# Moving slot 1's last sums and the spread of reciprocals to GpSimd, the output stores behind a stack load, and slot 0's first high halves to VectorE

### What is the reference?

```python
# layer 0: masked attention
scores = where(adj > 0, q @ k.T / sqrt(32), NEG)            # 8 heads
x = layernorm(x + (softmax(scores) @ v) @ Wo + bo)
# layer 1
x = layernorm(x + relu(((1 + eps) * x + adj @ x) @ W1 + b1) @ W2 + b2)
# layer 2
h = (epsilon * x + adj @ x) @ W1 + b1
x = layernorm(x + silu(rmsnorm(h) * w) @ W2 + b2)
# layer 3: L = I - normalised adj
pre = xn @ W_self + (L @ xn) @ W_neigh                      # xn: layernorm(x) * gamma + beta
x = layernorm(x + softplus(pre))                            # softplus = max(pre,0) + log(1 + exp(-|pre|))
```

### What was edited?

- In the first pair, slot 1's last sums are made by GpSimd (finish_rows), with the clipping and the addition of the residual as two operations; VectorE's residual and add_log leave the stream, and its statistics for slot 1 come at steps 10 and 11 in place of 6 and 7. GpSimd's bias for slot 1 is moved behind the output rows.
- The reciprocals have two buffers; VectorE inverts, GpSimd spreads them over the columns (spread), for every set of both pairs. In the first pair GpSimd's biases for layer 0 come behind the first two spreads.
- The first pair's outputs are stored by SyncE behind slot 0's second stack in the next pair's program.
- Slot 0's high halves for layer 1 (L = 0) are made by VectorE just behind its normalisation, three steps after the last tile, where the low halves now are as well; before, ScalarE made them at the last step.

```diff
--- before.py
+++ after.py
@@ -214,7 +214,7 @@
         RBS = sb("rbs", [P, N])
         NMAX = sb("nmax", [P, MASKED])
         RS = sb("rs", [P, 2, SET_TILES])
-        RR = sb("rr", [P, SET_TILES])
+        RR = sb("rr", [P, 2, SET_TILES])
 
         STATS = two("stats", [P, NB, 6])
         MV = two("mv", [P, NB, 2])
@@ -387,7 +387,7 @@
         act_exp = signal("act_exp", tiles)
         act_pT = signal("act_pT", [i for i in tiles if not by_vector(i)])
         act_rb = signal("act_rb", range(SETS))
-        act_xh = signal("act_xh", [(L, s, h) for L in range(2) for s in SLOTS for h in range(2)])
+        act_xh = signal("act_xh", [(L, s, h) for L, s in ((0, 1), (1, 0), (1, 1)) for h in range(2)])
         act_agg = signal("act_agg", [(L, s, c) for L in (1, 2) for s, c in chunks])
         act_hid = signal("act_hid", hids)
         act_xnT = signal("act_xnT", [(s, *n) for s in SLOTS for n in ((0, 0), (1, 0), (1, 1))])
@@ -403,12 +403,13 @@
         dve_v = signal("dve_v", v1, ahead=v0)
         dve_max = signal("dve_max", tiles)
         dve_pT = signal("dve_pT", [i for i in tiles if by_vector(i)])
-        dve_recip = signal("dve_recip", [(p, n) for p in range(SETS) for n in range(2)])
+        dve_recip = signal("dve_recip", range(SETS))
         dve_attn = signal("dve_attn", range(SETS))
         dve_add = signal("dve_add", acc_blocks)
         dve_stat = signal("dve_stat", stat_blocks)
         dve_aggr = signal("dve_aggr", stat_blocks)
         dve_norm = signal("dve_norm", [n for n in norm_blocks if n[0] < 4])
+        dve_xh = signal("dve_xh", range(2))
         dve_xl = signal("dve_xl", [(L, s, h) for L in range(2) for s in SLOTS for h in range(2)])
 
         dve_agg = signal("dve_agg", [(L, s, c) for L in (1, 2) for s in SLOTS for c in range(DC + L - 1)])
@@ -418,14 +419,19 @@
         dve_hid = signal("dve_hid", hids)
         dve_yl = signal("dve_yl", blocks)
         dve_pre = signal("dve_pre", blocks)
-        dve_soft = signal("dve_soft", soft_parts)
+        dve_soft = signal("dve_soft", [(0, 0)])
         dve_log = signal("dve_log", [(s, part) for s, part in soft_parts if s])
+        last_soft = signal("last_soft", range(2))
 
 
         pool_res = signal("pool_res", [(1, 1), (1, 0), (2, 0), (2, 1)], ahead=[(0, s) for s in SLOTS])
         pool_var = signal("pool_var", norms)
         pool_rstd = signal("pool_rstd", norms)
         pool_sum = signal("pool_sum", [0])
+        pool_spread = signal("pool_spread", range(SETS))
+        pool_relu = signal("pool_relu", range(2))
+        pool_soft = signal("pool_soft", range(2))
+        pool_log = signal("pool_log", range(2))
         pool_out = signal("pool_out", blocks)
         pool_deg = signal("pool_deg", [(s, n) for s in SLOTS for n in range(6)])
 
@@ -606,6 +612,10 @@
                     present = [2 * it + s - 2 for s in SLOTS]
                     spill(it, 0, 1)
                     stack(it, 0, 1)
+                    for s in SLOTS if it > 1 else ():
+
+                        sp.wait_ge(*pool_out.at(it, (s, NB - 1), 1))
+                        sp.dma_start(out_v[present[s] - len(SLOTS)], XN[s][:, :, :]).then_inc(*stored[s].step("out"))
                     spill(it, 1, 1)
                     stack(it, 1, 1)
                     if it == 1:
@@ -664,10 +674,6 @@
                     for s in SLOTS if it < PAIRS else ():
                         spill(it, s, 0)
                         stack(it, s, 0)
-                    for s in SLOTS if it < PAIRS else ():
-
-                        sp.wait_ge(*pool_out.at(it, (s, NB - 1)))
-                        sp.dma_start(out_v[present[s]], XN[s][:, :, :]).then_inc(*stored[s].step("out"))
 
                 for s in SLOTS:
                     for h in range(2):
@@ -950,7 +956,7 @@
                             bank = work_bank(("rb", p))
                             pe.wait_ge(*bank_read(it, ("rb", p)))
 
-                            pe.wait_ge(*dve_recip.at(it, (p, 1)))
+                            pe.wait_ge(*pool_spread.at(it, p))
                             for b in range(2):
                                 cols = slice((p % 2 * 2 + b) * P, (p % 2 * 2 + b + 1) * P)
                                 last = pe.transpose(bank[:, cols], REXP[:, cols], ident[:, :])
@@ -1191,6 +1197,8 @@
 
                             if t < SET_TILES and j >= 2:
                                 act.wait_ge(*spilled[j - 2].at(it, (1, 0), 1))
+                            if it > 1 and SET_TILES <= t < 2 * SET_TILES and j == 1:
+                                act.wait_ge(*pool_log.at(it, 1, 1))
                             act.activation(PT[:, t // SET_TILES % 2, j, :, b % 2 * P:(b % 2 + 1) * P],
                                            work_bank(("pT", t))[:, :].rearrange("p (k q) -> p k q", q=P),
                                            ACT.Copy).then_inc(*act_pT.step(t))
@@ -1212,8 +1220,6 @@
                             act.activation(RBS[:, cols], work_bank(("rb", p))[:, cols], ACT.Copy).then_inc(*act_rb.step(p))
                         if TILES + LAG <= i < TILES + LAG + NB:
                             keep_adjT(it, 0, i - TILES - LAG)
-                        if i == STREAM - 1:
-                            x_hi(it, 0, 0)
                         if (it, i) == (1, 56):
                             split_hi("W1", w_up[1][0][:, :, :], w_up[1][1][:, :, :].bitcast(F32), w1_hi)
                         if (it, i) == (1, 60):
@@ -1356,7 +1362,7 @@
                         if L < 3:
                             dve.wait_ge(*dve_add.at(it, (L, s, b // 2 if L == 0 else b)))
                         elif s:
-                            dve.wait_ge(*dve_log.at(it, (1, b // 2)))
+                            dve.wait_ge(*(pool_log.at(it, b // 2) if it < PAIRS else dve_log.at(1, (1, b // 2))))
                         elif b == 0:
                             dve.wait_ge(*(pool_sum.at(it, 0) if it < PAIRS else (last_sum, 1)))
                         dve.bn_stats(STATS[s][:, b, :], src[:, b, :]).then_inc(*dve_stat.step((L, s, b)))
@@ -1382,7 +1388,13 @@
 
                     for h in range(2):
                         rows = slice(2 * h, 2 * h + 2)
-                        dve.wait_ge(*act_xh.at(it, (L, s, h)))
+                        if (L, s) == (0, 0):
+
+                            dve.wait_ge(*dve_norm.at(it, (0, 0, 2 * h + 1)))
+                            dve.tensor_copy(XH[0][:, rows, :], XN[0][:, rows, :]).then_inc(*dve_xh.step(h))
+                            dve.wait_ge(*dve_xh.at(it, h))
+                        else:
+                            dve.wait_ge(*act_xh.at(it, (L, s, h)))
                         dve.tensor_tensor(XL[s][:, rows, :], XN[s][:, rows, :], XH[s][:, rows, :], ALU.subtract
                                           ).then_inc(*dve_xl.step((L, s, h)))
 
@@ -1462,13 +1474,14 @@
                     rows = SOFT_ROWS[s][part]
                     dve.wait_ge(*act_soft.at(it, (s, part, 0)))
                     dve.scalar_tensor_tensor(out=PA[s][:, rows, :], in0=PA[s][:, rows, :], scalar=0.0, in1=XN[s][:, rows, :],
-                                             op0=ALU.max, op1=ALU.add).then_inc(*dve_soft.step((s, part)))
+                                             op0=ALU.max, op1=ALU.add
+                                             ).then_inc(*(last_soft.step(part) if s else dve_soft.step((s, part))))
 
                 def add_log(it, s, part):
 
                     rows = SOFT_ROWS[s][part]
                     dve.wait_ge(*act_soft.at(it, (s, part, 2)))
-                    dve.wait_ge(*dve_soft.at(it, (s, part)))
+                    dve.wait_ge(*(last_soft.at(1, part) if s else dve_soft.at(it, (s, part))))
                     total = dve.tensor_tensor(PA[s][:, rows, :], PA[s][:, rows, :], TMP[s][:, rows, :], ALU.add)
                     if s:
                         total.then_inc(*dve_log.step((s, part)))
@@ -1509,12 +1522,8 @@
 
                 def finish_before(it, i):
 
-                    if i in (2, 3):
-                        residual(it, 1, i - 2)
-                    if i in (4, 5):
-                        add_log(it, 1, i - 4)
-                    if i in (6, 7):
-                        statistics(it, 4, 1, range(2 * (i - 6), 2 * (i - 6) + 2))
+                    if i in (10, 11):
+                        statistics(it, 4, 1, range(2 * (i - 10), 2 * (i - 10) + 2))
 
 
                 dve.wait_ge(consts_made, CONSTS)
@@ -1580,20 +1589,17 @@
 
                             if t < SET_TILES and j >= 2:
                                 dve.wait_ge(*spilled[j - 2].at(it, (1, 0), 1))
+                            if it > 1 and SET_TILES <= t < 2 * SET_TILES and j == 1:
+                                dve.wait_ge(*pool_log.at(it, 1, 1))
                             dve.tensor_copy(PT[:, t // SET_TILES % 2, j, :, b % 2 * P:(b % 2 + 1) * P],
                                             work_bank(("pT", t))[:, :].rearrange("p (k q) -> p k q", q=P)
```

(52 more changed lines are left out.)

### What does the profiler show before the change?

How to read it: one execution, slowest core, us unless ns; L and a number is a source line. 1 busy time by engine, 2 the same in 40 slices (tenths; PEclk the granted TensorE clock), 3 DMA queues, 4 the chain that set the end, 5 groups by cost and what they waited for, 6 DMA issues and landing times.

```text
span 473.7 us, 8390 instructions; the slowest of 8 cores (468.4 to 473.7 us)
## 1 busy us (share of the span) xinstructions
PE 441.6 (93%) x2978; PEld 362.0 (76%) x2978; DVE 353.0 (75%) x857; ACT 298.3 (63%) x625; POOL 109.8 (23%) x105
## 2 busy tenths in 40 slices
PE   8788999999999999999998799999999999999980
PEld 7576777777889878989886567777788976989870
DVE  5788989994668655587868898999565755577866
ACT  3458989894845228447565798997584336446552
POOL 1003000022734272020426500000368350010211
PEclk9798999999999999999999999999999999999995
DMA  7499857969900200005297486910510000000002
GB/s 189 158 228 298 217 145 214 260 150 328 286 1 1 68 0 1 1 1 200 68 237 210 111 242 180 263 72 13 166 68 1 0 1 0 2 0 1 1 0 89
DMA packets 29800, 52.98 MB, mean 112 GB/s; under 512 B 2032, under 2 KB 12400, under 8 KB 29680
## 3 DMA queue, kind: packets, MB, share of 16 engines
q1 hardware_dynamic: 29760, 52.45, 39.3%
HBM read 41.96 MB, written 14.68 MB: 120 GB/s over the span
## 4 chain that ended last, share of the span: by engine, by line
PE 80%; DVE 11%; ACT 3%; issue 3%; DMA 2%; SPq 0%; POOLq 0%; DVEq 0%; POOL 0%; ACTq 0%
PE bank L793 15%; PE bank L770 12%; PE bank L944 10%; PE bank L933 7%; PE bank L749 6%; PE bank L977 6%; PE bank L692 4%; PE bank L752 3%; PE bank L733 3%; PE bank L851 2%; PE bank L865 2%; PE bank L815 2%; DMA pT<-in_x_turned 2%; PE bank L718 2%; PE bank L887 1%
## 5 line engine op out<-in xcount | busy, mean ns | idle before, releaser
L1202 ACT ACTIVATE probs<-masked,nmax 128x512 f32<-128x512 f32 x128 | 91.8, 721 | 21.3 <-DVE nmax L1563 21.0
L1563 DVE CUSTOM_DVE_ANT_0 masked<-bank,mask 128x512 f32<-128x512 f32 x128 | 85.1, 684 | 5.4 <-PE bank L933 5.3
L944 PE MATMUL bank<-ident,probs 128*128 128x128 f32 x512 | 77.4, 275 | 2.8 <-DVE adjT_raw L1294 1.2
L944 PEld LDWEIGHTS bank<-ident,probs 128*128 128x128 f32 x512 | 62.8, 142 | 15.8 <-DVE adjT_raw L1294 3.0
L933 PE MATMUL bank<-stk 128*128 128x512 f32 x128 | 60.5, 477 | 5.1 <-DVE nmax L1563 4.9
L1442 DVE TENSOR_TENSOR hid_lo<-hid_z_cat,hid_hi 128x512 fp32r<-128x512 f32 x32 | 22.7, 710 | 31.6 <-ACT hid_z_cat L1109 31.0
L1101 ACT ACTIVATE hid_hi<-hid_z_cat,vectors 128x512 fp32r<-128x512 f32 x32 | 23.1, 723 | 32.4 <-PE bank L793 31.7
L1194 ACT ACTIVATE pT<-bank 128x512 f32<-128x512 f32 x72 | 41.9, 588 | 1.7 <-PE bank L944 1.7
L770 PE MATMUL bank<-stk,v_hi 128*128 128x512 f32 x128 | 41.4, 404 | 0.0
L933 PEld LDWEIGHTS bank<-stk 128*128 128x128 f32 x128 | 24.1, 189 | 20.0 <-DVE nmax L1563 14.1
L1583 DVE COPY pT<-bank 128x512 f32<-128x512 f32 x56 | 38.4, 685 | 0.0
(11 more groups left out here) (176 smaller groups left out, 1079.9 us busy)
## 6 DMA issues: line engine op xcount, KB each, us to landing
stk<-qk_parts SPq DMA_DIRECT2D x56, 256.0 KB, 6.6
qk_parts<-adjT_raw SPq DMA_DIRECT2D x8, 512.0 KB, 3.7
adjT_raw<-in_adj_turned SPq DMA_DIRECT2D x4, 1024.0 KB, 9.7
v_lo<-whole_V SPq DMA_DIRECT2D x4, 1024.0 KB, 11.8
qk_parts<-pT SPq DMA_DIRECT2D x6, 512.0 KB, 5.3
probs<-in_adj SPq DMA_DIRECT2D x2, 1024.0 KB, 14.0
pT<-in_adj SPq DMA_DIRECT2D x2, 1024.0 KB, 15.1
res<-in_x SPq DMA_DIRECT2D x4, 512.0 KB, 10.4
```

Of the source, the lines that this page charges most:

```text
L944: last = pe.transpose(bank[:, k * P:(k + 1) * P], PR[:, t % PROBS, k * P:(k + 1) * P], ident[:, :])
L1202: act.activation(PR[:, i % PROBS, :], SM[:, i % MASKED, :], ACT.Exp, scale=-1.0, bias=NMAX[:, i % MASKED:i % MASKED + 1], accum_out=RS[:, ...
L1563: dve.tensor_tensor_reduce(SM[:, i % MASKED, :], banks[4 + i % SCORE_BANKS][:, :], MASK[s][:, b, :], -float(HD) ** -0.5, 3.0e38, ALU.add, ...
```

### How long did it take before?

| what | number |
|---|---|
| median of 3 runs | 478.78 us |
| the profiled execution | 475.58 us, its slowest core spans 473.7 us |
| TensorE busy | 441.6 us, 93% of the span |
| VectorE busy | 353.0 us, 75% |
| ScalarE busy | 298.3 us, 63% |
| GpSimd busy | 109.8 us, 23% |
| TensorE's share of the chain that ended last | 80%, VectorE's 11% |
| mean granted clock, by core | 0.978 to 0.992 |

### Did it help?

Change in run time: -0.9%.

The changed kernel takes 474.49 us, the median of 4 runs (471.17 to 475.40), beside 478.78 us for the kernel before, the median of 3 runs: ratio 0.991, 95% interval 0.9882 to 0.9939. That is 4.3 us less, and by the interval 2.9 to 5.7. A fourth run of the kernel before took 507.45 us and, like every run in the chip's slower state, is left out of the comparison. The profiled execution took 474.95 us. Its slowest core, core 6, spans 472.8 us; the median of the eight cores is 467.8 us (471.5 before).

The account below looks back on a forecast made before the run. VectorE was taken to bound the handover between pairs, TensorE the stream elsewhere. Terms 2.9 + 0.6 + 0.4 - 0.6 gave 3.3 us saved: 478.8 - 3.3 = 475.5 us, range 473.8 to 477.6.

Parts of the forecast that it names:

- VectorE sets the handover: Where pair one hands to pair two: VectorE's slot 1 work delays the maxima the next scores need; TensorE idles 5.28 us.
- its statistics, put later, run beside other work of TensorE: Handover: four steps later, projections of the next queries and keys occupy TensorE, hiding part of the statistics' cost, perhaps 0.6 us.
- Residuals and log sums off VectorE: Handover: two 800 ns residuals, two 681 ns log sums and one 317 ns spread leave VectorE; about 2.9 us on the chain.
- Statistics four steps later: Handover: statistics, 2.9 us in all, half of it slot 1's, move beside TensorE's projections; perhaps 0.6 us hides.
- 0.6 us back for ScalarE, close behind: A deduction of 0.6 us from the gain, because ScalarE's exponentials and copies are close behind.
- The spread saves VectorE 0.3 us: Handover: one spread of 317 ns leaves VectorE, counted within the 3.3 us busy, about 2.9 us on the chain.
- The stores have no early reader: First pair's output stores, moved later: nothing reads them early; no gain or loss entered in the sum.
- Both stream ends: Spread leaves VectorE's chain, high halves leave ScalarE; TensorE is occupied there, so 0.2 us for each pair, 0.4 in the sum.
- GpSimd is done near 256 us, 262 with the first rows: Handover: GpSimd's two halves, 7.2 us from about 248.5, end near 256 us; four normalisations of 1.24 us end near 262.
- The two steps that failed: The spread's 317 ns off VectorE in the handover, and the stores having no early reader, with no term in the sum.

### Why was the prediction right in direction and size, and where it was wrong?

**Main cause.** The kernel is 4.3 us faster because VectorE no longer makes slot 1's residuals and log sums between the first maxima of the second pair, and makes its statistics four steps later. GpSimd makes the sums now, in time that it had free. The handover, the time from the pair's first score to its first attention product, fell from 21.4 to 17.2 us in a core whose first score was not held. TensorE's waits in it fell from 5.2 to 1.7 us; the other 0.7 us shows as shorter busy time of the same products (16.2 to 15.5 us), whose ends are modelled, and stays untraced. With these sums and statistics moved alone the handover fell to 17.4 us, with the spread, or the stores and high halves, moved alone it stayed at 21.4.

**That gain is kept only with two other parts.** Moved alone, the sums and statistics gave 477.72 us, ratio 0.9988 (0.9970 to 1.0006). The whole change without the store move gave 476.73 us (0.9976), and without GpSimd's spread 476.88 us (0.9976), beside 0.991 for the whole. The spread moved alone gave 1.0005. So the parts don't add: each of the two is worth about 0.0066 of the time (0.9976 - 0.991), some 3 us, once the sums are moved, and the spread none without them. The whole was not run again beside these two, and by the intervals 3 us can be 1.4 to 5. The traces bear the sign out: the second stream took 62.1 us in all cores with the whole, 64.4 to 66.0 without GpSimd's spread, 62.5 to 65.9 without the store move. GpSimd's bias for slot 1 was moved in every kernel that moved the sums, so what it would have done in its old place is open.

**The forecast** was 475.5 us, in a range from 473.8 to 477.6; 474.49 us was measured. That VectorE sets the handover, and that its statistics, put later, run beside other work of TensorE, held. Point by point:

- *Residuals and log sums off VectorE: about 2.6 us (2.9 with a spread of 0.3).* Moved with the statistics they gave 4.0 us (21.44 to 17.44), the statistics alone gave 1.4, which leaves 2.6. With the spread it fell by 0.3 more, to 17.17. Held, in this order of taking the parts; the sums without the statistics were not run.
- *Statistics four steps later: 0.6 us.* Mis-sized: alone this took 1.4 us off the handover. It also delayed slot 1's stored rows and with them the next stack, which I did not count; alone it made the kernel slower, 481.09 us, ratio 1.0058 (1.0038 to 1.0078).
- *0.6 us back for ScalarE, close behind.* Not seen as a loss: ScalarE did become full (9.8 of 10 us), and one wait of 0.3 us for its exponentials appeared, yet the handover fell by 4.3 us where 2.9 + 0.6 - 0.6 = 2.9 was forecast for it. This is the largest error of the sum.
- *The spread saves VectorE 0.3 us.* Right for the handover, and it failed by what it left out. GpSimd's bias for slot 1, moved behind the output rows, falls beside the spread of the second set. A spread left on VectorE there takes 2.4 us in place of 0.29, and TensorE waits 1.6 us, in each core of both kernels that kept it on VectorE with the sums moved. The Trainium skill, SBUF — State Buffer, section "SBUF: two separate sides", has VectorE, in a two-port mode or with two inputs in SBUF, and GpSimd share one pair of ports by an exclusive lock: whichever starts first gets it "for the whole instruction; the other fully blocks". The trace agrees for this pair: the bias began 0.08 us ahead, and both ended within 0.15 us of each other. It does not agree for GpSimd's power of 128x4: it began 0.31 us ahead and lasted 1.04 us, and the spread beside it took 0.29 us. The measurement decides.
- *The stores have no early reader.* True of the stored rows and wrong as a reason to price the move at nothing. SyncE works through its program in order: with the stores ahead, it stood until slot 1's rows were normalised (273.1 us on one core) and issued slot 0's second stack at 278.9 us, in place of 266.1, 9.5 us later counted from the pair's first score. All eight cores then waited 0.3 to 3.2 us at score tile 32, the first that reads it. The other parts of the change made this worse from both sides. Counted from the pair's first score, the kernel before issues the stack at 24.7 to 26.6 us and comes to the tile at 41.9 to 42.5, with no wait. Without the store move the stack goes out at 26.8 to 28.8 us, and with the whole change, where no core waits, at 18.3 to 19.8, with the tile at 37.9 to 39.4.
- *Both stream ends: 0.4 us in all.* Mis-sized: the streams fell by 0.8 and 0.4 us and the stretches behind them rose by 0.1 each, so about 1.0 us. The high halves are worth 0.3 us per pair there, and the spread, which alone takes 0.8 and 0.3 us off the streams, costs 0.4 in the same place. Of the first stream's 0.8, 0.4 is the wait before its last products (1.21 to 0.79 us); I did not trace the rest.
- *GpSimd is done near 256 us, 262 with the first rows.* It was, at 255.7 and 262.7 us on core 2, but for the end time two errors cancel: the two halves took 8.4 us in place of 7.2, as clipping 128x512 took 1.50 us where 1.2 was assumed, and they began at 247.3 us in place of 248.5. The Trainium skill, GPSIMD Engine Reference, section "Engine selection", puts two-input work at half of VectorE's speed and one-input work near full rate; here the two-input addition took 1.29 us and VectorE's 0.68, which agrees, but the one-input clip (1.50 us) was slower than the addition, and a normalisation of 128x256, one input too, took GpSimd 1.24 us and VectorE 0.41. The measurement decides.

Several terms were too small and the time still came within 1 us of the forecast, in part by luck. The two steps that failed cost nothing here only because the change carries both guards, GpSimd's spread and the store move, which the forecast priced at 0.3 us and at nothing. And the median core's own time, from its first score to its end, fell by 5.2 us, the measured time by 4.3. The slowest core of the profiled execution shows what can take the rest: it spans 472.8 us beside a median of 467.8. It waited 2.29 us at the pair's first score and then ran at a lower clock, so that its handover took 18.3 us, and its first stream took 63.7 us in place of 62.4, with one wait of 1.2 us for ScalarE's exponentials. A core of the kernel with only the stores and high halves moved shows that wait too. The wait at the first score is for slot 0's first stack, whose issue came 6.4 us behind its source's, 5.1 on a core without the wait; cores of every kernel here show such waits (1.95 us on one core of the kernel before), so they are not new with the change.

### What carries over to other kernels?

When work leaves the engine that sets a stretch, look at what the faster stretch now meets: the next transfer in the same in-order queue, and the operations that slide beside each other on VectorE and GpSimd. Test a bundle by leaving one part out as well as by making one part alone; here the spread made alone was worth nothing, and left out cost about 3 us. Put a store that waits for a late result behind the loads that the next stretch needs.

### What was not expected of the hardware?

- A VectorE copy of 128x256 from SBUF to SBUF took 2.39 to 2.45 us in place of 0.29 while GpSimd added two SBUF tiles (2.37 us), an addition begun about 0.1 us earlier. A copy that began 0.91 us before the end of such an addition took 1.06 us. One that began 0.13 us ahead of a GpSimd subtraction of 2.41 us took 0.29. So did the copy in the last lines here, inside GpSimd's power of 128x4; beside GpSimd's normalisations, with 0.1 us of overlap or next to it, it took 0.29 to 0.32 us. Kernel before, core 2:

```profile
96.45 0.29 DVE L1594 COPY rexp<-rr 128x256 f32<-128x256 f32 x1
96.58 2.41 POOL L1795 TENSOR_TENSOR w_lo<-w_lo,w_hi 128x1024 fp32r<-128x1024 f32 x1 [48.47 <-ACT w_hi L1180]
...
105.86 1.04 POOL L1744 TENSOR_TENSOR rstd<-ve,neg_half 128x4 f32<-128x4 f32 x1
...
106.17 0.29 DVE L1594 COPY rexp<-rr 128x256 f32<-128x256 f32 x1
```

- After waits of nearly the same length (1.59 and 1.66 us) the granted clock of one core read 0.68 over the 5 us from 280 to 285 us and that of another 1.00, and the first core's stream was 1.5 us longer. On the slowest core of the changed kernel the clock fell from 2.4 to 1.2 GHz after TensorE had resumed from its wait of 2.29 us (0.68 from 255 to 260 us): products of 256 columns that had started 0.12 us apart started 0.21 us apart, and its handover was 1.1 us longer than the 17.2 of the others.
